# A state-space stage whose chunks are prepared and finished beside the scan loop, with C rows spread by DMA

**Trace summary.** How to read it: one execution, slowest core, us unless ns; L and a number is a source line. 1 busy time by engine, 2 the same in 40 slices (tenths; PEclk the granted TensorE clock), 3 DMA queues, 4 the chain that set the end, 5 groups by cost and what they waited for, 6 DMA issues and landing times. The chain is left out here.

```text
span 973.4 us, 12307 instructions
## 1 busy us (share of the span) xinstructions
PE 771.3 (79%) x4172; PEld 492.2 (51%) x4172; DVE 631.1 (65%) x1186; ACT 351.2 (36%) x619; POOL 567.0 (58%) x481
## 2 busy tenths in 40 slices
PE   5688899467459999899581993989898985699993
PEld 3244455243159998799481331323232322458992
DVE  5588788689923332232167569999999987642335
ACT  4356577323113332233100365444434420122323
POOL 3886622333356777777654006999999961461333
PEclk9689999879869999999895986999999998599997
DMA  2968496090026877774181140443554100375923
GB/s 67 192 141 181 103 234 276 10 350 1 22 49 251 248 258 229 250 262 155 54 324 36 36 126 6 102 108 108 108 108 108 64 2 0 136 272 189 304 89 87
DMA packets 68738, 137.46 MB, mean 141 GB/s; under 512 B 13063, under 2 KB 40877, under 8 KB 66500
## 3 DMA queue, kind: packets, MB, share of 16 engines
q1 hardware_dynamic: 58468, 123.12, 42.0%
q0 software_dynamic: 7616, 13.21, 5.6%
q10 hardware_dynamic: 2592, 0.34, 0.2%
HBM read 111.23 MB, written 27.83 MB: 143 GB/s over the span
## 5 line engine op out<-in xcount | busy, mean ns | idle before, releaser
L1576 POOL TENSOR_TENSOR m_dbu<-m_du,m_bs 128x1024 f32<-128x1024 f32 x64 | 148.7, 2348 | 2.6 <-DVE m_h L1760 2.6
L1920 PE MATMUL m_acc<-m_hc,identity 128*128 128x512 f32 x256 | 127.8, 623 | 25.2 <-DVE m_hc L1771 25.0
L1760 DVE TENSOR_TENSOR_SCAN m_h<-m_da,m_dbu 128x1024 f32<-128x1024 f32 x64 | 144.2, 2272 | 0.4 <-ACT m_da L1650 0.4
L1192 DVE TENSOR_TENSOR e_a<-e_px,e_silu 128x480 f32<-128x480 f32 x64 | 42.1, 658 | 138.9 <-ACT e_silu L1145 138.9
L1650 ACT ACTIVATE m_da<-m_delta,m_nega 128x510 f32<-128x510 f32 x128 | 83.0, 680 | 109.7 <-DVE m_h L1760 109.7
L1081 POOL DMA_INDIRECT e_g<-expert_rows,row_table x80 | 76.8, 960 | 41.5 <-issue 23.5
L484 DVE TENSOR_REDUCE a_mx<-a_s 128x2 f32<-128x512 f32 x128 | 84.3, 688 | 24.2 <-PE a_s L595 22.0
L1920 PEld LDWEIGHTS m_acc<-m_hc,identity 128*128 128x128 f32 x256 | 44.2, 191 | 105.4 <-DVE m_hc L1771 57.8
L1096 POOL DMA_INDIRECT pick_results<-e_out,row_table x80 | 79.3, 991 | 26.9 <-issue 23.4
L434 ACT ACTIVATE a_pt<-a_s 128x512 f32<-128x512 f32 x128 | 73.2, 598 | 40.6 <-PE a_s L608 39.0
L1145 ACT ACTIVATE e_silu<-e_px 128x480 f32<-128x480 f32 x64 | 36.5, 570 | 110.4 <-PE e_px L1292 110.4
(11 more groups left out here) (346 smaller groups left out, 1423.3 us busy)
## 6 DMA issues: line engine op xcount, KB each, us to landing
w<-in_w1T_dram SPq DMA_DIRECT2D x16, 1536.0 KB, 12.6
s_w<-in_wts_dram SPq DMA_DIRECT2D x22, 768.0 KB, 5.1
m_bs<-state_inputs SPq DMA_DIRECT2D x16, 1024.0 KB, 8.1
w<-in_w2T_dram SPq DMA_DIRECT2D x16, 768.0 KB, 14.1
pick_results<-a_zero SPq DMA_DIRECT2D x16, 512.0 KB, 10.0
e_z<-pick_results SPq DMA_DIRECT2D x16, 512.0 KB, 10.7
a_bounce<-a_part SPq DMA_DIRECT2D x8, 768.0 KB, 5.0
m_cs<-state_inputs SPq DMA_DIRECT2D x16, 256.0 KB, 3.3
```

Source lines behind the costliest of these rows:

```text
L1576: pool.tensor_tensor(dBu[m % SRING][:], du[:, :, c * CH:(c + 1) * CH], row, ALU.mult).then_inc(dBu_ready, 1)
L1760: v.tensor_tensor_scan(hst[m % SRING][:].rearrange("p h t -> p (h t)"), dA[m % 2][:].rearrange("p h b t -> p (h b t)"), dBu[m % SRING][:]. ...
L1920: x = pe.matmul(acc[h][:], ident[:], hC[m % HRING][:, h, :], start=False, stop=(n == DS - 1))
```

**Starting point.**

| what | before |
|---|---|
| time, median of 3 runs | 975.22 us (974.91 to 975.31) |
| the profiled execution's own time | 975.41 us |
| its span in the profile | 973.4 us |
| state-space stage: first instruction, last | 523.7 us, 828.9 us |
| busy over the span: PE, DVE, ACT, POOL | 771.3, 631.1, 351.2, 567.0 us |
| 602 to 700 us: PE, DVE, ACT, POOL busy of 98 us | 84.5, 98.0, 42.1, 93.0 us |
| granted TensorE clock, 602 to 700 and 700 to 800 us | 0.96 and 1.00 |

**Reference program.**

```python
def _mamba(h, ...):
    u, z = jnp.split(h @ in_proj_w, 2, axis=-1)
    u = jax.nn.silu(_causal_dwconv(u, conv_w, conv_b))
    dt, Bm, Cm = jnp.split(u @ x_proj_w, [DT_RANK, DT_RANK + D_STATE], axis=-1)
    delta = jax.nn.softplus(dt @ dt_w + dt_b)
    A = -jnp.exp(A_log)
    dA = jnp.exp(jnp.einsum('bld,dn->bldn', delta, A))
    dBu = jnp.einsum('bld,bln,bld->bldn', delta, Bm, u)
    def step(hst, inp):
        dA_t, dBu_t, C_t = inp
        hst = dA_t * hst + dBu_t
        return hst, jnp.einsum('bdn,bn->bd', hst, C_t)
    ...
    y = (ys.transpose(1, 0, 2) + u * D) * jax.nn.silu(z)
    return y @ out_proj_w
h = _layernorm(x, ln_g, ln_b)
h = h + (h @ sq_w + sq_b)
y = _mamba(h, ...)
y = y * (y @ srw_w + srw_b)
return residual + res_scale * y
```

**Modification.** Only chunk 0 is prepared ahead of the loop. The preparation of chunk c+1 is placed between the units of chunk c, on the engines' queues, and so are out_proj, copy, srw and gate of a finished chunk and the first norm's rows. Two PSUM banks that held C rows serve these side jobs. All C rows are now spread into SBUF by DMA in groups of four, as B rows are, and VectorE reads them there. GpSimd reads out 19 units instead of 16. `lost` and `logs`, work arrays of softplus, stand in SBUF and hold one chunk; `delta` and `du` hold two chunks. Loads are waited for in groups instead of all together. The diff's core, first the constants, rings and banks:

```diff
-SHARE = 4
+POOLED = [(2, 5, 8, 11, 14)] * (NCH - 1) + [(2, 6, 10, 13)]
...
-        Cs = [sb(f"cs{i}", [P, CH]) for i in range(2)]
+        Cs = [sb(f"cs{i}", [P, BG, CH]) for i in range(CRING)]
...
-        pC = [psum(f"pc{i}", [P, CH]) for i in range(2)]
+        side = [psum(f"side{i}", [P, CH]) for i in range(2)]
...
+        def row_of(ring, p, m):
+            return ring[p][:, m % BG, :].unsqueeze(1).to_broadcast([P, DH, CH])
```

The two engines' read-outs:

```diff
-                v.tensor_tensor(hC[m % HRING][:], hst[m % SRING][:], pC[j % 2][:].unsqueeze(1).to_broadcast([P, DH, CH]),
-                                ALU.mult).then_inc(hC_ready, 1)
+                v.tensor_tensor(hC[m % HRING][:], hst[m % SRING][:], row_of(Cs, p % CRING, m), ALU.mult
+                                ).then_inc(hC_ready, 1)
...
-                pool.tensor_tensor(hC[m % HRING][:], hst[m % SRING][:], row, ALU.mult).then_inc(pool_hC_ready, 1)
+                pool.tensor_tensor(hC[m % HRING][:], hst[m % SRING][:], row_of(Cs, p % CRING, m), ALU.mult
+                                   ).then_inc(pool_hC_ready, 1)
```

In GpSimd's loop:

```diff
+                if n == 14 and c + 1 < NCH:
+                    delta_u(c + 1)
```

The softplus passes on VectorE:

```diff
+            def lose(c):
...
+                step(v.tensor_scalar(lost[:], du[:, c % 2], 1.0, -1.0, ALU.add, ALU.add))
+            def keep(c):
+                step.wait()
+                step(v.tensor_tensor(lost[:], du[:, c % 2], lost[:], ALU.subtract))
+            def add_logs(c):
...
+                step(v.tensor_tensor(lost[:], logs[:], lost[:], ALU.add))
+            def finish(c):
...
+                v.tensor_tensor(delta[:, c % 2], delta[:, c % 2], lost[:], ALU.add).then_inc(delta_ready, 1)
```

In VectorE's loop:

```diff
+                if c > 1 and n == 0:
+                    gate(c - 2, SIDE_B)
+                if c == NCH - 1 and n == 7:
+                    gate(c - 1, SIDE_B)
+                if c + 1 < NCH:
+                    if n == 8:
+                        lose(c + 1)
+                    if n == 9:
+                        keep(c + 1)
+                    if n == 10:
+                        add_logs(c + 1)
+                    if n == 11:
+                        finish(c + 1)
+                if c + 2 < NCH:
+                    if n == 12:
+                        convolve(c + 2, DC - 1, SIDE_B)
+                    if n == 13:
+                        convolve(c + 2, 0, SIDE_B)
+                    if n == 14:
+                        convolve(c + 2, 1, SIDE_B)
+                        convolve(c + 2, 2, SIDE_B)
```

In ScalarE's loop:

```diff
+                if n == 1 and more:
+                    u_part(c + 1, SIDE_A)
+                if n in (2, 3, 13, 14):
+                    act.wait_ge(centre_ready, 1)
+                    first_norm(c * TPC + (2, 3, 13, 14).index(n))
+                if n == 4 and c:
+                    out_part(c - 1, SIDE_B)
+                if n == 5 and more:
+                    rows_part(c + 1, SIDE_A)
+                if n == 7 and more:
+                    act.wait_ge(dBu_ready, DS * c)
+                    size(c + 1, 0, SIDE_B)
+                    raw(c + 1, 0, SIDE_B)
+                if n == 8 and more:
+                    size(c + 1, 1, SIDE_A)
+                    raw(c + 1, 1, SIDE_A)
+                if n == 9 and more:
+                    e_part(c + 1)
+                if n == 10 and more:
+                    ln_part(c + 1)
+                if n == 12:
+                    z_part(c)
```

In TensorE's loop:

```diff
-            broadcast(0, 0, 0)
-            for m, c, n in units():
-                if m + 1 < UN and not on_pool(m + 1):
-                    broadcast(m + 1, (m + 1) // DS, (m + 1) % DS)
-                add(m, c, n)
+            for m, c, n in units():
+                add(m, c, n)
+                more = c + 1 < NCH
+                if n == 1 and more:
+                    dbc(c + 1, SIDE_A)
+                if n == 1 and c:
...
+                    project(c - 1, SIDE_B)
...
+                    dl(c + 1, 0, SIDE_B)
+                    dl(c + 1, 1, SIDE_A)
...
+                    z(c, 0, SIDE_B)
...
+                    u_second(c + 2, SIDE_B)
...
+                    through_srw(c - 1, SIDE_B)
+                if n == 14 and not more:
+                    pe.wait_ge(z_ready, DH * NCH)
+                    turn_back(0, SIDE_A)
+                    turn_back(1, SIDE_B)
```

More of the change, by code:

```diff
@@ L1415, in mamba @@
         hC = [sb(f"hc{i}", [P, DH, CH]) for i in range(HRING)]
-        logs = (hC[0][:], hC[1][:], gT[:, 0:DH], gT[:, DH:2 * DH])
         acc = [psum(f"acc{h}", [P, CH]) for h in range(DH)]
-        pC = [psum(f"pc{i}", [P, CH]) for i in range(2)]
+        side = [psum(f"side{i}", [P, CH]) for i in range(2)]
         dA = [psum(f"da{i}", [P, DH, 2, S]) for i in range(2)]
-        bank = ([x[:] for x in (*acc, *pC)]
+        bank = ([x[:] for x in (*acc, *side)]
                 + [x[:, h].rearrange("p b t -> p (b t)") for x in dA for h in range(DH)])
-        lost = [x[:].rearrange("p h b t -> p h (b t)") for x in dA]
+        SIDE_A, SIDE_B = bank[2], bank[3]
         vecs = {"g": 0, "b": 1, "sq_b": 2, "srw_b": 3, "scale": 4, "conv_b": 6, "dt_b": 8, "D": 10}
@@ L1459, in units, with pool_units, dve_units @@
                 yield m, m // DS, m % DS
-        ZE = DH * NCH // 2
-        z_bank = [1, 4, 5, 6, 0, 1, 2, 3]
         def on_pool(m):
-            return m % SHARE == SHARE - 1
-        def dve_unit(m):
-            return m - m // SHARE
+            return m % DS in POOLED[m // DS]
+        def pool_units(m):
+            return sum(on_pool(k) for k in range(m))
+        def dve_units(m):
+            return m - pool_units(m)
         def wait_read_out(eng, m):
             if on_pool(m):
-                eng.wait_ge(pool_hC_ready, m // SHARE + 1)
+                eng.wait_ge(pool_hC_ready, pool_units(m) + 1)
@@ L1475, in wait_read_out, with tokens @@
             else:
[L1476 to L1486, removed]
+                eng.wait_ge(hC_ready, dve_units(m) + 1)
+        def tokens(c):
+            return slice(c * CH, (c + 1) * CH)
+        def row_of(ring, p, m):
+            return ring[p][:, m % BG, :].unsqueeze(1).to_broadcast([P, DH, CH])
@@ L1488, in _ @@
         @block.sync
         def _(sp):
-            for dst, src in ((sq, "sq_w"), (srw, "srw_w"), (win, "in_proj_w"), (wdt, "dt_w")):
-                sp.dma_start(dst[:], io[src]).then_inc(loaded, 16)
+            sp.dma_start(sq[:], io["sq_w"]).then_inc(sq_loaded, 16)
+            sp.dma_start(wconv[:], io["conv_wT"][:, 0:P].unsqueeze(0).to_broadcast([P, DC, P])).then_inc(conv_loaded, 16)
+            sp.dma_start(win[:], io["in_proj_w"]).then_inc(conv_loaded, 16)
+            sp.dma_start(taps[:], io["conv_w"][P:DI]).then_inc(conv_loaded, 16)
@@ L1507, in spread_b @@
                     sp.wait_ge(dBu_ready, BG * (p - BRING + 1))
-                sp.dma_start(Bs[p % BRING][:], brows[g * BG:(g + 1) * BG, c * CH:(c + 1) * CH].unsqueeze(0)
-                             .to_broadcast([P, BG, CH])).then_inc(b_loaded[p % BRING], 16)
+                sp.dma_start(Bs[p % BRING][:], brows[c, g * BG:(g + 1) * BG, :].unsqueeze(0).to_broadcast([P, BG, CH])
+                             ).then_inc(b_loaded[p % BRING], 16)
             def spread_c(p):
[L1512 to L1519, removed]
+                c, g = p // (DS // BG), p % (DS // BG)
+                if p >= CRING:
+                    last = BG * (p - CRING + 1)
+                    sp.wait_ge(hC_ready, dve_units(last))
+                    sp.wait_ge(pool_hC_ready, pool_units(last))
+                sp.dma_start(Cs[p % CRING][:], brows[c, DS + g * BG:DS + (g + 1) * BG, :].unsqueeze(0)
+                             .to_broadcast([P, BG, CH])).then_inc(c_loaded[p % CRING], 16)
+            for p in range(UN // BG):
                 spread_b(p)
-            for p in range(2):
                 spread_c(p)
[L1523 to L1528, removed]
         @block.gpsimd
@@ L1584, in _ @@
         def _(act):
[L1585 to L1588, removed]
+            for n in ("g", "b", "sq_b"):
+                act.dma_start(col(n), io["m_" + n].unsqueeze(1)).then_inc(ln_loaded, 16)
             for n in ("conv_b", "dt_b", "D"):
@@ L1591, in _, with g_part @@
                     act.dma_start(col(n, h), io["m_" + n][h * P:(h + 1) * P].unsqueeze(1)).then_inc(vec_loaded, 16)
-            act.wait_ge(loaded, 16 * NLOAD)
-            act.wait_ge(vec_loaded, 16 * NVEC)
-            for c in range(NCH):
+            act.dma_start(col("srw_b"), io["m_srw_b"].unsqueeze(1)).then_inc(vec_loaded, 16)
+            act.dma_start(col("scale"), io["res_scale"].unsqueeze(1).to_broadcast([P, 1])).then_inc(vec_loaded, 16)
+            def g_part(c):
                 act.wait_ge(hT_psum, c + 1)
@@ L1613, in dl @@
[L1613 to L1624, removed]
-                act.activation(du[:, :, at], du[:, :, at], ACT.Exp, scale=-1.0).then_inc(e_ready, 1)
@@ L1636, in _, with u_part @@
-            act.wait_ge(z_read, ZE)
-            for c in range(NCH // 2):
```

(299 more changed lines are left out.)

209 lines of the change are left out of this document (69 added, 140 removed).

**Estimate beforehand.** It took GpSimd's and VectorE's mutually exclusive passes to bound the loop: from about 551, 268 us, 3 us for the last gate and 18 us of finish give 840 against 829, 12 us slower: 987.2 us, range 960 to 1006.

**Outcome.** Run time went up by 0.8%.

| what | before | after |
|---|---|---|
| median of 5 runs each, side by side | 975.31 us (974.91 to 979.40) | 984.40 us (980.27 to 986.71) |
| ratio after to before, 95% interval | | 1.008 (1.0048 to 1.0112) |
| the profiled execution's own time, its span | 975.41, 973.4 us | 984.94, 983.2 us |
| front: VectorE's first instruction of the stage to the first scan | 523.78 to 601.72: 77.9 us | 524.70 to 561.80: 37.1 us |
| loop: first scan to the end of the last gated product | to 804.38: 202.7 us | to 821.02: 259.2 us |

The change made the kernel slower by about 9 us. The front gave 40.8 us and the finish 8.9 us, and the loop took 56.5 us back. The two traces differ by another 3 us outside the stage, where the program is the same; runs of one kernel spread as far, and we don't explain it.

A forecast was written before the change was run, and what follows sets the result against it.

The forecast's parts named there:

- The exclusion: In the loop: VectorE read-outs with both inputs in SBUF and GpSimd's passes exclude each other, so the loop needs their sum.
- The loop as the sum of both engines' passes: State-space loop: GpSimd's 87 passes, 204 us, plus VectorE's 45 read-outs and 9 softplus passes, 64 us: 268 us.
- The front: Preparation before the first scan: three chunks' preparation leaves it, so the first scan comes near 557, 44 us earlier.
- 3 us from GpSimd's last pass to the last gate: End of the loop: 3 us for the last gate, added after the 268 us of both engines' passes.
- 18 us of finish: After the loop: only the last chunk's chain stays, an estimated 7 us less than about 25, leaving 18 us.
- the four terms: State-space stage's end: GpSimd's start about 551, loop 268 us, last gate 3 us, finish 18 us; 840 against 829.
- The other side: Rival for the loop: read-outs fit between GpSimd's passes, and the kernel ends near 955 us; faster given 0.22.
- VectorE's own 226 us: Loop under the rival: VectorE's 64 scans at 2.27, 45 read-outs at 1.19 and 27 us of inserted passes.

**Why the prediction was right.**

The forecast was 987 us, slower by 12, because VectorE's read-outs would exclude GpSimd's passes; 984.4 us was measured, slower by 9. The main cause of the loss is that exclusion: the change moved the C row of VectorE's read-out from PSUM to SBUF, so that both of its inputs stand there. It was shown in both kernels, with a stand-in row each time. The changed kernel, with one PSUM bank freed, took 982.70 us; with the row factor put into that bank and all else kept it took 966.44, and was then faster than the kernel before, at 978.79 on the same chip. In the kernel before, moving this operand alone to SBUF took it from 978.79 to 1013.72 us. Of the 56.5 us by which the change made the loop longer, 14.8 went with the operand back in PSUM; the other 41 are mostly passes that the change inserted, which the shorter front and finish, 49.7 us, would have paid for.

- *The exclusion, read from one addition beside GpSimd in another stage* (1.23 instead of 0.69 us). This held. GpSimd's passes took 2.33 us at the shortest and 3.32 in the median, and VectorE's read-outs 1.19 us and up to 3.40; with the operand back in PSUM the read-outs, and all but a few of GpSimd's passes, were at the short one. The Trainium skill's page "SBUF — State Buffer", section "SBUF: two separate sides", says that the engine that comes second blocks fully for the other's instruction. The trace agrees to some 0.1 us both ways: a VectorE pass that waited, of 1.19 us, ended 1.08 us after GpSimd's, and a GpSimd pass that waited, of 2.34 us, ended 2.2 us after VectorE's.
- *The loop as the sum of both engines' passes, 268 us from GpSimd's start at 551.* By the trace it ran from 554.75 to 811.66, 257 us. The sum charged every VectorE pass in full, 54 times 1.19 us or 64 us, but GpSimd's 87 passes, 204 us undisturbed, took 253: they lost about 50. A typical one started when VectorE's pass had some 1.1 us left and so lost 0.98 us, not 1.19.
- *The front, with the first scan 44 us earlier.* It shrank by 41 us, from 77.9 to 37.1, and GpSimd started 3.8 us later than the sum has it.
- *3 us from GpSimd's last pass to the last gate.* It was 9.4 us: VectorE had two read-outs left, and TensorE's backlog of additions then kept it waiting for 5.8 us. Against its size this term was furthest off; in microseconds the loop was.
- *18 us of finish.* It took 15.6. The errors of the four terms, +3.8, -11, +6.4 and -2.4 us, nearly cancel, so that the total came so close is in part luck. Luck, too, is that a part of the measured loss lies outside the stage, where the forecast had nothing: in the two traces the stage itself is 6.8 us longer, where the sum gives 12.
- *The other side, 955 us, if VectorE's own 226 us ruled.* Without the read-outs' exclusion VectorE did rule, but its loop took 244 us and the kernel 966. The 226 left out the waits: VectorE stood idle for some 12 us, and nine softplus passes and three before them took 28.7 us instead of about 13, held up by GpSimd as well. Against that, neighbouring passes of VectorE overlap in the trace by some 0.08 us each, about 10 us over the loop, which the 226, a sum of lengths, does not have: VectorE was busy for 232 us.

**What to carry to other kernels.**

When an engine takes over data that another fetched, look at which memory its operands then stand in, not only at the work that the other engine is spared. Where GpSimd and VectorE both run nearly all the time, price a VectorE pass with two SBUF inputs as time of both engines, and add up the two engines' passes (here the sum was 268 us and the loop took 257); passes of one shape that take either their shortest time or one fixed time more are the sign to look for. In the kernel before, the matmuls that put the row in PSUM took 55.3 us of TensorE, and VectorE did not wait ahead of its read-outs (0.0 us idle); with these matmuls kept and the row read from SBUF it took 34.9 us more. What the changed kernel would take with the real C row in PSUM, and these matmuls beside its other work, was not measured.

**What the runs showed of the hardware that had not been expected.**

- Whichever engine waited, its pass ended a nearly fixed time after the other's: VectorE's, of 1.19 us, 1.08 us after GpSimd's, and GpSimd's, of 2.34 us, 2.2 us after VectorE's. By these durations about 0.1 us of a waiting pass fell within the other engine's.
- A softplus pass with one input that went from an SBUF source to PSUM took 1.23 us in the kernel before; with its output in SBUF it took 0.69 us. It too was held up by GpSimd, and once longer than one GpSimd pass: with the row factor in PSUM it took 6.06 us while GpSimd ran on, and ended only after two further GpSimd passes had started and ended. No read-out with two SBUF inputs waited for more than one (longest 3.41 us). What decides who goes first was not tried.
